# First weighted sum of a graph kernel: the blocks move into eight units, a loop for the rest, and the scaled copy on ScalarE

**Trace summary.** The page is one execution under the profiler, slowest core; times in us unless marked ns, Lnnn a source line. Parts: engine busy times, 40 slices in busy tenths (PEclk is TensorE's granted clock), DMA queues, the critical chain, the costliest instruction groups (busy, mean ns, idle before and its releaser), DMA issues.

```text
span 4677.1 us, 227772 instructions
## 1 busy us (share of the span) xinstructions
PE 3849.3 (82%) x103291; PEld 3142.0 (67%) x103291; DVE 3633.8 (78%) x4577; ACT 1937.2 (41%) x2437; POOL 940.8 (20%) x810
## 2 busy tenths in 40 slices
PE   5631884948728589999999997998998899999996
PEld 4631774948728567777777776998997566666665
DVE  5974676786875899899889886555555999999996
ACT  5200102001010066666666664664664454554543
POOL 0565757744144061000000000000000000000000
PEclk8975695977858799999999998998998899999998
DMA  6843252632415311111111113553553000000000
GB/s 155 261 140 49 73 169 72 177 117 81 147 21 141 119 53 60 56 60 60 58 59 58 60 57 112 178 178 127 179 178 103 8 11 10 11 10 10 11 10 18
DMA packets 240238, 404.47 MB, mean 86 GB/s; under 512 B 110258, under 2 KB 167860, under 8 KB 239524
## 3 DMA queue, kind: packets, MB, share of 16 engines
q1 hardware_dynamic: 213928, 383.16, 26.3%
q0 software_dynamic: 25472, 10.79, 1.2%
q10 hardware_dynamic: 184, 0.08, 0.0%
HBM read 287.89 MB, written 110.03 MB: 85 GB/s over the span
## 4 chain that ended last, share of the span: by engine, by line
PE 68%; DVE 13%; issue 6%; POOL 4%; ACT 2%; DMA 2%; DVEq 0%; SPq 0%; ACTq 0%
PE psum L1125 19%; PE psum L1098 16%; PE psum L1165 13%; PE psum L928 10%; PE psum L1086 3%; DVE space L1655 2%; POOL heads_d L618 2%; POOL gath L626 2%; PE psum L896 1%; PE psum L884 1%; PE psum L870 1%; PE psum L1174 1%; DVE space L1435 1%; PE psum L1009 1%; DVE V L1420 1%
## 5 line engine op out<-in xcount | busy, mean ns | idle before, releaser
L782 ACT COPY space<-psum 128x784 f32<-128x784 f32 x1184 | 964.0, 814 | 674.2 <-PE psum L1098 672.9
L1098 PEld LDWEIGHTS psum<-space 64*128 64x128 bf16 x56832 | 828.4, 94 | 315.9 <-issue 162.5
L1098 PE MATMUL psum<-space 64*128 64x49 bf16 x56832 | 961.7, 184 | 89.6 <-issue 45.6
L1125 PE MATMUL psum<-space,X 128*64 128x256 f32 x7252 | 1020.1, 392 | 3.4 <-ACT space L782 2.8
L1655 DVE TENSOR_TENSOR space<-space 128x2352 bf16<-128x2352 bf16 x592 | 814.9, 1377 | 0.0
L928 PE MATMUL psum<-table,space 128*128 128x56 bf16 x24300 | 678.3, 189 | 116.3 <-DVE space L1305 75.8
L928 PEld LDWEIGHTS psum<-table,space 128*128 128x128 fp8e4 x24300 | 664.0, 96 | 130.6 <-issue 115.7
L1647 DVE TENSOR_TENSOR space<-space,V 128x2048 bf16<-128x2048 bf16 x592 | 721.0, 1218 | 0.0
L1165 PE MATMUL psum<-space 128*128 128x192 bf16 x7252 | 628.1, 247 | 10.4 <-ACT space L815 10.4
L1302 DVE TENSOR_REDUCE space<-psum 128x1512 f32 (+1 forms) x300 | 519.6, 1734 | 139.6 <-PE psum L928 135.1
L1165 PEld LDWEIGHTS psum<-space 128*128 128x128 bf16 x7252 | 594.7, 98 | 36.1 <-issue 35.5
(11 more groups left out here) (286 smaller groups left out, 2910.6 us busy)
## 6 DMA issues: line engine op xcount, KB each, us to landing
space<-adj_d SPq DMA_DIRECT2D x148, 784.0 KB, 4.3
space<-onehots SPq DMA_DIRECT2D x240, 432.0 KB
adj_d<-space SPq DMA_DIRECT2D x222, 192.0 KB
onehots<-space SPq DMA_DIRECT2D x60, 432.0 KB, 3.5
space<-digit_rows SPq DMA_DIRECT2D x60, 378.0 KB
adj_d<-space SPq DMA_DIRECT2D x74, 208.0 KB
space<-cw_d SPq DMA_DIRECT2D x37, 160.0 KB, 2.3
cw_d<-space SPq DMA_DIRECT2D x4, 1184.0 KB, 13.2
```

The costliest lines, as they stand in the source:

```text
L782: nc.scalar.copy(A[:, h, :, b * P:(b + 1) * P].rearrange("p a (w s) -> p w a s", w=2)[:, :, :, c:c + UC], psum[:, 2 + 2 * (k % 2):4 + 2 * ...
L1098: mm = nc.tensor.matmul(psum[:, 2 + 2 * (k % 2) + w, c * NB:(c + 1) * NB], ohlo[lo:hi, ring, col // 2, :, col % 2], ohw[lo:hi, ring, r, co ...
L1125: mm = nc.tensor.matmul(pb[6][half:half + F, 0:2 * P], X[:, a, :], A[:, 1 - h, a, :], start=(a < 2), stop=(a >= NB - 2))
```

**Old kernel.**

| what | value |
|---|---|
| median of three runs | 4675.85 us |
| profiled execution, its own time / span of its trace | 4678.93 us / 4677.1 us |
| PE, DVE, ACT busy over the whole span | 82%, 78%, 41% |
| in 1700 to 2780 us (1080 us): PE, DVE, ACT busy | 1052.09, 971.46, 711.24 us |
| granted TensorE clock in that stretch | 1.00 |
| time of one pair, 1900 to 2700 us: 800 us for 3224 / 128 pairs | 31.7 us |
| ScalarE's copy of the codes (L777, 128x392), mean | 488 ns |
| block stage, 2950 to 2982 us: PE at L1165, in a loop | no idle time |

**Reference program.**

```python
e = el[src] + er[dst] + rel_w[etype]
e_exp = jnp.exp(e - segment_max(e, dst)[dst])
a = e_exp / segment_sum(e_exp, dst)[dst]
out = segment_sum(a[:, None] * nfeat[src], dst)
```

**Change tried.** In the first sum, TensorE's units 0 to 6 are each followed by seven blocks of the pair before; units 8 to 15 are a loop of two rounds of four units without blocks, with the small products of the slots behind it. ScalarE makes hi_both, the high one-hots scaled by 256, one step ahead, in place of VectorE; VectorE signals the low one-hots by a semaphore of their own. In the second sum TensorE's order is as it was.

```diff
+FIRST = 8
+SLICE = 7
+BODY = 4
-MIXED = (NB - 1) // PART * EVERY + 1
+MIXED_OF = [NB // SLICE + 1, (NB - 1) // PART * EVERY + 1]
...
+            def scaled_codes(i, h, t):
+                act.wait_ge(hi_made, i * (2 * HS) + (h * HS + t + 1))
+                nc.scalar.activation(hi_both[:, t % 2, :, :, :], ohhi[:, t % 2, :, :, :], ACT.Identity,
+                                     scale=byte_of[:, 0:1]).then_inc(codes_ready, 1)
...
+                    if unit and n == 0 and k % 2 == 0 and (k + 2 < 2 * GU or not fixed or 2 * i + h + 1 < NDB):
+                        scaled_codes(i, h, k // 2 + 1)
...
-                    if mix and k == MIXED:
+                    if mix and k == MIXED_OF[n]:
...
+            def blocks_of_pair(h, lo, hi):
+                for a in range(lo, hi):
+                    half = F * (a % 2)
+                    mm = nc.tensor.matmul(pb[6][half:half + F, 0:2 * P], X[:, a, :], A[:, 1 - h, a, :], start=(a < 2), stop=(a >= NB - 2))
+                if hi == NB:
+                    mm.then_inc(mixed, 1)
...
+            def looped_pair(n, i, h, unit=True, mix=True, put=True):
+                for k in range(FIRST):
+                    if unit:
+                        products_of_unit(n, i, h, k)
+                    if put and k == 2:
+                        spots(n, i, h)
+                    if mix and k < NB // SLICE:
+                        if k == 0:
+                            before_blocks(n, i, h)
+                        blocks_of_pair(h, k * SLICE, (k + 1) * SLICE)
+                if unit:
+                    with pe.Fori(0, (2 * GU - FIRST) // BODY) as more:
+                        for k in range(FIRST, FIRST + BODY):
+                            products_of_unit(n, i, h, k, more)
+                if mix:
+                    rows_of_slots(n, i, h, put)
+                if n == 0 and 2 * i + h + 2 < NDB:
+                    turn_weights(2 * i + h + 2)
...
                 nc.vector.tensor_tensor(ohhi[:, ring, :, :, :], pairs_of(cw[:, h, P + t * HC:P + (t + 1) * HC], NB), table(NB), ALU.is_equal).then_inc(hi_made, 1)
-                nc.vector.tensor_tensor(ohlo[:, ring, :, :, :], pairs_of(cw[:, h, t * HC:(t + 1) * HC], P), table(P), ALU.is_equal)
+                low = nc.vector.tensor_tensor(ohlo[:, ring, :, :, :], pairs_of(cw[:, h, t * HC:(t + 1) * HC], P), table(P), ALU.is_equal)
+                if n == 0:
+                    low.then_inc(lo_made, 1)
                 dve.wait_ge(hi_made, done + 1)
-                if n == 0:
-                    nc.vector.tensor_scalar(hi_both[:, ring, :, :, :], ohhi[:, ring, :, :, :], byte_of[:, 0:1], None, ALU.mult).then_inc(codes_ready, 1)
```

More of the change, by code:

```diff
@@ L326, in gnn @@
         w_kept = sem("w_kept"); codes_stored = sem("codes_stored"); w_stored = sem("w_stored"); cw_loaded = [sem("cw_loaded0"), sem("cw_loaded1")]
-        hi_made = sem("hi_made"); codes_ready = sem("codes_ready"); hot_ready = sem("hot_ready")
+        hi_made = sem("hi_made"); codes_ready = sem("codes_ready"); lo_made = sem("lo_made"); hot_ready = sem("hot_ready")
         adj_psum = sem("adj_psum"); adj_made = sem("adj_made"); wgt_psum = sem("wgt_psum"); wgt_made = sem("wgt_made")
@@ L805, in _ @@
             act.wait_ge(sums_stored, 16)
+            scaled_codes(0, 0, 0)
             weighted_sum(0)
@@ L1071, in _, with products_of_unit @@
                 carries(2 * LAYERS + n, back=int(n == 2))
-            def products_of_unit(n, i, h, k):
+            def products_of_unit(n, i, h, k, more=None):
                 u = i * (4 * GU) + (n * NDB * 2 * GU + h * 2 * GU + k + 1)
                 hot = i * (2 * HS) + (n * NDB * HS + h * HS + k // 2 + 1)
-                early = k if isinstance(i, int) and n + i + h == 0 else 2
+                early = k if n + i + h == 0 else 2
+                if more is not None:
+                    u = more * BODY + u
+                    hot = more * (BODY // 2) + hot
                 ring = (k // 2) % 2
@@ L1080, in products_of_unit @@
                     if k % 2 == 0:
+                        pe.wait_ge(lo_made, hot)
                         pe.wait_ge(codes_ready, hot)
@@ L1083, in products_of_unit @@
                         pe.wait_ge(adj_made, u - 2)
+                    if more is not None:
+                        pe.sem_inc(pe_ok, 1)
                     for c in range(UC):
@@ L1100, in products_of_unit, with spots, before_blocks @@
                 mm.then_inc(wgt_psum, 1)
+            def spots(n, i, h):
+                D = i * 2 + (n * NDB + h)
+                pe.wait_ge(slots_copied, D - 1)
+                pe.wait_ge(spot_ready, D - 1)
+                for b in range(2):
+                    there = pb[7][:, (2 + b) * P:(3 + b) * P]
+                    mm = nc.tensor.matmul(there[0:F, :], slots2[:, h, b, :], spot[:, h, b, :], start=True, stop=True)
+                mm.then_inc(spotted, 1)
+            def before_blocks(n, i, h):
+                D = i * 2 + (n * NDB + h)
+                if n == 0 and 2 <= D + 1 < NDB:
+                    pe.wait_ge(pair_step, 5 * (D + 1) + 1)
+                pe.wait_ge(wgt_made, i * (4 * GU) + (n * NDB * 2 * GU + h * 2 * GU))
+                if n or 2 * i + h > 1:
+                    pe.wait_ge(rowt_ready, D - 1)
@@ new lines, in blocks_of_pair, with rows_of_slots @@
+            def blocks_of_pair(h, lo, hi):
[4 more added lines that the diff above has]
+                    mm.then_inc(mixed, 1)
+            def rows_of_slots(n, i, h, put):
+                D = i * 2 + (n * NDB + h)
+                pe.wait_ge(rowt_ready, D)
+                if put:
+                    pe.wait_ge(summed, D - 1)
+                for b in range(2):
+                    mm = nc.tensor.matmul(pb[7][:, b * F:(b + 1) * F], rowT[:, 1 - h, b * P:(b + 1) * P], fold[:, :], start=True, stop=True)
+                mm.then_inc(slot_rows, 1)
@@ L1102, in pair @@
             def pair(n, i, h, unit=True, mix=True, put=True):
-                D = i * 2 + (n * NDB + h)
+                if n == 0:
+                    looped_pair(n, i, h, unit, mix, put)
+                    return
                 for k in range(2 * GU):
@@ L1108, in pair @@
                     if put and k == 2:
[L1109 to L1115, removed]
-                        if k == 0:
[L1117 to L1121, removed]
-                        done = (k + 1) // EVERY * PART
[L1123 to L1136, removed]
+                        spots(n, i, h)
@@ new lines, in pair @@
+                    if mix and k < MIXED_OF[n]:
+                        if k == 0:
+                            before_blocks(n, i, h)
+                        done = (k + 1) // EVERY * PART
+                        if k == MIXED_OF[n] - 1:
+                            blocks_of_pair(h, done - PART if (k + 1) % EVERY == 0 else done, NB)
+                        elif (k + 1) % EVERY == 0:
+                            blocks_of_pair(h, done - PART, done)
+                    if mix and k == MIXED_OF[n] + 1:
+                        rows_of_slots(n, i, h, put)
```

**Forecast.** TensorE was taken to bound the first sum. Its 30.3 us a pair plus 2.7 us of waits and 0.3 us for ScalarE gave 33.3 to 34 against 31.7 us, +72 us on 36 pairs: 4746 us, range 4712 to 4795 us.

**After the run.** New time over old: 1.0270, so slower.

The changed kernel takes 4802.86 us (median of eight runs, 4789.56 to 4814.35) against 4676.03 us for the kernel before in the same comparison: ratio 1.0270, 95% interval 1.0253 to 1.0288. It is 127 us slower.

A forecast was written before the change was run, and what follows sets the result against it.

The forecast's parts named there:

- the forecast's main step: First sum, units 7 to 15 without blocks: TensorE wants a step each 2.1 us and gets one each 3.0 us.
- VectorE's pace: First sum: without the multiply a step takes 3.0 us, not 3.33; four after unit 7 take 12.0 us with the hand-over.
- TensorE's own time: First sum: units' products, 49 blocks at 0.255 us and small products take about 30.3 us a pair.
- The waits: Units 7 to 15: TensorE waits 2.7 us a pair, 12.0 us against its own 9.3 us; few waits elsewhere.
- the loop, taken as free: Loop over the units without blocks: no cost, judged from the gapless loop of the block stage.
- the price: ScalarE's scaled copy in the first sum: about 0.8 us, as for its other 784 elements.
- ScalarE's step: First sum: 3.0 us for two units, level with VectorE; the copy of the pair's row adds 0.3 us.
- its low end: First sum: lower end of the forecast pair time of 33.3 to 34 us, against 31.7 us before.
- The strongest way to the other side: First sum: steps ready early, TensorE runs 30.3 us unbroken, 1.3 us a pair back, 4630 us; chance of faster 0.12.

**Why the direction was right and the size was not.**

The forecast was 4746 us, 4712 to 4795 us, slower; measured were 4802.86 us, 127 us slower in place of about 70.

**What costs the time is the order of TensorE's work.** With all 49 blocks put beside units 0 to 6, units 7 to 15 have none beside them, and there TensorE's products for two units take 2.1 us, while VectorE needs 2.9 us for the one-hots of two and ScalarE's scaled copies come 3.16 to 3.28 us apart. With the new order alone, and the multiply back on VectorE, the kernel took 4809.5 us (+137); with the multiply on ScalarE alone, in the old order, 4673.5 us (ratio 0.9999). That bears out the forecast's main step, that the blocks had covered the engines that feed TensorE and no longer do. With two buffers VectorE gets only one step ahead: in the changed kernel, idle for 2.85 us before, it begins its step at 2005.69 us, right after unit 7's products end at 2005.65.

**How the 127 us are made up.** A quiet pair, in which the clock stays at 1.00 and TensorE doesn't stop amid a unit, takes 34.65 us in place of 31.6, which is 110 us over 36 pairs. Pairs with stops or a lower clock bring it to the 116 us between the profiled executions, and 11 us lie between these and the medians. Taken away one after another, the causes give this: with no scaling at all the new order still cost 85 us, and with VectorE's step also cut from 2.9 us to TensorE's own 2.1 us, 49 us. So about 42 us went with the scaled copy and about 36 us with VectorE's pace. These are steps of one sequence and not shares that hold by themselves: in the last of these kernels TensorE's stops amid the weights' products had grown to 22.2 us in 800, and in the changed kernel they are 7.4 us, as against 6.4 before the change. Blocks in sevens and a lower clock are in the 49 us too; how much each of them is, the runs don't part.

**The step that failed: TensorE's own time.** The forecast took a block as 0.255 us wherever it stands, and 30.3 us of TensorE's own work for a pair, the same before and after. The trace of before has 30.9 us busy and only 0.84 us idle a pair, not the 1.4 us of waits that the forecast put there, and after the change it is 31.5 us busy. The blocks are the part that can be named: four take 1.02 us, but seven take 1.88 us (a unit with them 2.92 us, less 1.04 us), so the 49 take 13.2 us a pair, where the forecast had 12.5 us; the kernel before needs 12.8 us, as its last block stands alone and takes 0.58 us. What else the 0.6 us more of busy time are, no run takes apart. The waits were off by less: the forecast had 2.7 us a pair and 0.3 us on top, and 3.29 us of idle time were measured.

**The second: the loop, taken as free.** Within the loop, TensorE's products start 0.35 us after the scaled copy that they wait for has ended; with the loop written out, 0.10 us. That lengthens three waits of a pair, and quiet pairs take 34.65 us with the loop and 34.3 us without, some 13 us in all. It isn't the cause of the loss, as the kernel with the loop written out took 4816.8 us (ratio 1.0302 against 1.0270): there, stops amid the weights' products went from 7.4 to 16.1 us in 800, and the clock fell far more often.

**ScalarE: the price was missed, its step was not, the chain was.** The forecast took the scaled copy at about 0.8 us, like the copy of 784 elements out of PSUM (814 ns), and ScalarE's step at 3.0 us, level with VectorE's. The copy takes 950 ns; but from start to start it holds ScalarE for 0.85 us, the other copies are a little shorter than in the forecast's sum, and where ScalarE runs without a pause its step is 3.00 us (with the loop written out, 2025.66 to 2028.66). In the changed kernel it is 3.16 to 3.28 us, as ScalarE waits in its turn: the scaled copy releases TensorE's next unit, ScalarE must copy that unit's weights when they are done, and the next scaled copy stands behind that. So ScalarE rather than VectorE ends nearly all of TensorE's waits: 62 of about 75 us of idle time in 800. It also holds back the codes' products, 0.3 us ahead of the weights' products, at which the forecast let the stretch end. With a constant for the per-partition scale the copy took 859 ns and the kernel 4790.7 us, 12 us less, and a quiet pair 0.38 us less, four times the 0.09 us. The Trainium skill's page "ScalarE: Activation LUTs", section "What ACT_TABLE_LOAD costs", states that each operand of one value per partition adds about 93 ns to an activation. The 91 ns measured here agree.

An estimate from these figures closes the sum: its low end was 33.3 us a pair, and the blocks add 0.7, the loop 0.35 and the codes' earlier wait 0.3, which gives 34.65 us.

**Put at nothing: the clock, and stops amid a unit.** The forecast took neither into account. In the changed kernel they are small: of 36 pairs three take 36.3 to 37.4 us in place of 34.65, and the clock is at 0.50 for 13.6 us of the 1080 from 1700 to 2780 us, which can cost 7 us at most. With the multiply on VectorE in the new order it is 112 us. In the slowest of the three, TensorE stops before the last product of a unit, and then the granted clock falls. Timeline of PE, and windows of 4 us:

```profile
2601.54 0.79 PE L1118 MATMUL psum<-space 64*128 64x49 bf16 x47
2603.99 0.18 PE L1118 MATMUL psum<-space 64*128 64x49 bf16 x1 [1.66 <-issue]
2604.80 0.37 PE L1104 MATMUL psum<-space 128*128 128x49 bf16 x8 [0.63 <-issue]
...
2606.41 1.18 PE L1118 MATMUL psum<-space 64*128 64x49 bf16 x48
```

```profile
2600.00:2604.00 4.00, 2.17 (x112) 1.95 (x112) 3.21 (x5) 3.51 (x7) 0.00 (x0) 1.00 0.29 102
2604.00:2608.00 4.00, 2.97 (x113) 2.51 (x112) 3.36 (x4) 3.22 (x6) 0.00 (x0) 0.69 0.00 0
2608.00:2612.00 4.00, 3.92 (x116) 3.68 (x117) 2.63 (x3) 3.48 (x7) 0.00 (x0) 0.50 0.06 16
```

TensorE was busy 2.17 of 4 us, and then ran at 0.50 for some 7 us. That is 1.2 GHz, the lower of its two levels. The Trainium skill's page "TensorE: Matmul & The Clock Gate", section "What's actually happening", has these two levels and none between them. The traces agree: all their clock records are 0.50 or 1.00. The kernel before has no 2 us slice under 0.99 between 1700 and 2780 us; at the start of its first sum, at 1661 us, it has 3.4 us at 0.50. Of the changed kernel's executions, the fastest, 4789.6 us, has a mean clock of 0.895, and one of the slowest, 4813.6 us, has 0.887.

**What held.** The direction, the order as its cause, and VectorE's pace: three of its steps come 2.90 us apart (3.0 in the forecast), and from unit 7's end to the end of the next pair's first step they take 12.15 us (12.0). The strongest way to the other side, steps ready early enough for TensorE to run unbroken, didn't come about.

**Two expectations beside it failed too.** Moving only the multiply, in the old order, was thought to be worth something: it took the waits for VectorE away, and the same 0.7 us a pair stood behind ScalarE's queue. And with five blocks beside each of nine units and four beside a tenth, so that only six units are bare, the kernel still took 4797.1 us: the length of the bare stretch isn't by itself the measure of the loss. There the blocks took 14.0 us a pair in place of 12.8, and the copy of the pair's rows added a wait of 0.97 us.

**What to carry to other kernels.**

Work of the bounding engine that needs nothing from the others is cover for those that feed it; spread it so that in every stretch as long as the buffers reach, the bounding engine takes at least as long as its slowest feeder. Sum the feeders' time for that stretch, not for the whole period: ScalarE was busy for 66% of the stage before the change, and yet had no room in the few units where it mattered. Follow the waits in both directions: an operation that stands on the second engine behind its copy of the first engine's result, and that releases the first engine's next piece, closes a chain, and each 0.1 us in it, of a copy or of a hand-over, is paid at every turn. An operation's price on another engine is to be taken with its operands as they are, here 950 ns against 814 ns for as many elements. And a price read from one grouping, four blocks in 1.02 us, doesn't hold for another, seven in 1.88 us.

**What the runs showed of the hardware that wasn't expected.**

- **Odd numbers of blocks cost more.** Consecutive blocks write alternate halves of the output's partitions. One alone, the last in the kernel before, took 0.58 us, four 1.02 us, five 1.44 us, seven 1.88 us. An estimate from the first three: 0.16 us for a group, 0.43 us for two blocks and 0.42 us for one without a partner, which gives 1.87 us for seven. So a block without a partner costs as much as two; no run changed only this.
- **TensorE can stop amid a unit to wait for its instructions.** It did so in every kernel here, mostly in stretches of short products (48 matmuls and as many weight loads in 0.73 us) with no blocks between or in the first units behind, for up to 2.4 us, both with and without the loop. The profile names no engine for the end of such a stop, but all 160 of more than 0.1 us from 1900 to 2700 us ended 1.1 to 1.6 us after a 16 KB packet of the instruction queue had landed. They were 6.4 us of 800 amid the weights' products before the change, 7.4 in the changed kernel, 16.1 with the loop written out, and 22.2 where the makers of its inputs were as fast as TensorE.
- **The clock fell after idle times of 0.7 to 1.7 us**, to 0.50 for 3 to 10 us at a time. Of the 2 us slices in 1700 to 2780 us, none of 540 was under 0.99 with 0.84 us of idle time a pair, 10 in the changed kernel, and 37, 56 and 77 with no scaling, with the loop written out, and with the multiply on VectorE. Idle time by itself doesn't order them: the changed kernel has the most idle time of these and the fewest such slices. Which idle times bring the clock down, no run here shows.
